# Address of the rectified values, and four changes of order, in a decoder block whose experts run on one core

## The chip, the core and the metric

The program runs on one core of a Trainium2 chip. The metric is the device time of one execution in microseconds (us). The core has five engines with instruction queues of their own: TensorE (PE in the profile, PEld for its weight loads), VectorE (DVE), ScalarE (ACT), GpSimd (POOL) and SyncE (SP, which issues DMAs here). They wait for each other by semaphores.

## The reference

What is computed, cut to its skeleton: a latent attention with three branches, a cross attention, and a mixture of eight experts that is computed densely, each behind a layer norm.

```python
x = layernorm(x + attn(x, ...))              # 8 x 256 x 256
x = layernorm(x + cross_attn(x, ctx, ...))
scores = x @ Wr + br                          # 8 experts
top, idx = top_k(scores, 2)
router = softmax(mask(top, idx))              # the other six enter as zeros
h = relu(einsum('btd,edh->bteh', x, W1) + b1) # all 8 experts, hidden 1024
y = einsum('bteh,ehd->bted', h, W2) + b2
x = layernorm(x + einsum('bte,bted->btd', router, y))
```

## The kernel before

The change touches the last stage, `expert_stage`, which takes the 2048 tokens as four groups of 512. A step `s` is one expert and one half of the tokens (16 steps), and has four quads; there are 64 quads `g`, `DENSE = 8` of which belong to the first expert. A quad computes four tiles of 128 hidden rows by 512 tokens in banks H0 to H3, and adds its share of the second matmul to banks Y0 to Y3, which gather four quads and are then read. Every product is made of three matmuls, since each operand is held as a high part and a remainder (`x_hi`, `x_lo`; `w_hi`, `w_lo`; `h_hi`, `h_lo`).

In the first eight quads (`hidden_dense`) the four tiles take 24 matmuls. In the other 56 (`hidden`) they take seven products of a Winograd scheme, 21 matmuls, whose operands are sums of weight quarters (`mix`, split into `mix_hi` and `mix_lo`) and differences of x (`dif_hi`, `dif_lo`). VectorE then forms the tiles from the products (`hidden_sums`, seven instructions), ScalarE rectifies each twice (`h_hi` and, in place, `h_sb`), and GpSimd subtracts to get `h_lo`. `outputs` on TensorE, 24 matmuls a quad, is issued one quad late: while quad g-1 is multiplied by its second weights, quad g goes through VectorE, ScalarE and GpSimd.

The order on each engine is written out by hand. On VectorE a loop over quads holds the sums and, after them, extra work at certain quads:

- At g = 0 to 3: the differences of x (`differences(p, which)`, 18 instructions for each p, in two blocks of nine), the remainder of the last 512 rows of x (`last_rows`), and the routing (`route`). `route` waits half way for an exponential that ScalarE makes after the tiles of quad 3. TensorE's `router` and first `outputs` wait for `last_rows`.
- At g % 4 == 0: `outputs(g // 4 - 1)` reads the four Y banks of the step that ended, with the routing weights (SCALAR_TENSOR_TENSOR, line 2224), and from the second expert on adds them to `total` (line 2238). TensorE starts the second matmul of the next step only when each bank has been read (`y_read`).
- At g % 8 in 6, 7, 0, 1: `high_slice`, three casts that make a quarter of the next expert's high weights (lines 2315 to 2317); GpSimd's `low_slice`, three subtractions, follows when they are done. At g = 16, 24, 32, 40, 48 and 56 the casts and the reading with additions fall at the same quad.

TensorE needs the first of the sums of quad g for the last of its seven products (`pe.wait_ge(sum_out, sums_of(g, 1))`).

At the end TensorE issues the second matmuls of the last two quads together, bank by bank, then turns `total` back (`turn_total`), and VectorE adds it to x, and normalises.

`placed` starts every tensor at a multiple of `LINE = 64` bytes, but `h_hi` and `h_lo` are allocated behind a filler of 32 bytes without it.

Of the kernel before, what the change touches and what calls it, by code (L numbers as in the profile page):

```python
# [8 lines left out]
F32R = mybir.dt.float32r  # L9
BF16 = mybir.dt.bfloat16  # L10
U8 = mybir.dt.uint8
ALU = mybir.AluOpType
# [3 lines left out]
P = 128  # L16
NB, T, C = 8, 256, 256
NT = T // P
NC = C // P
# [11 lines left out]
NTOK = NB * T  # L31
# [5 lines left out]
CH = 512  # L37
# [1879 lines left out]
def expert_stage(nc, outer, block, sh, ends, w, shares, out):  # L1917

    ctx = outer
    if True:  # L1920
        def sb(name, shape, dt=F32):
            return placed(nc, ctx, name, shape, dt)
# [8 lines left out]
        NQ = NHT // 2  # L1931
        STEPS = 2 * NE
        QUADS = STEPS * NQ
        DENSE = 2 * NQ
        RING = 2
# [12 lines left out]
        scT, b1, b2 = sh.turned, sh.b1, sh.b2  # L1948
        w_hi, w_lo, mix_hi, mix_lo = sh.w_hi0, sh.w_lo0, sh.mix_hi, sh.mix_lo
        h_sb = sb("h_sb", [P, 4, CH])  # L1950
        sb("half_line", [P, 8])
        h_hi = ctx.enter_context(nc.sbuf_tensor("h_hi", [P, RING, 4, CH], F32R))
        h_lo = ctx.enter_context(nc.sbuf_tensor("h_lo", [P, RING, 4, CH], F32R))
        dif_hi = sb("dif_hi", [P, 2, 4, CH], F32R)
        dif_lo = sb("dif_lo", [P, 2, 4, CH], F32R)
        mix = sb("mix", [P, MIX, CH])
# [3 lines left out]
        scaled = sb("scaled", [P, 2, CH])  # L1960
# [37 lines left out]

        def y_bank(g, b):

            return 4 * min(g, QUADS - 2) + b + 1

        def slice_after(g):

            e, q = (g - NQ - 2) // DENSE, (g - NQ - 2) % DENSE
            return (e + 1, q) if g >= NQ + 2 and q < NQ and e + 1 < NE else None
# [137 lines left out]
        def _(dve):  # L2144
            c = Chain(s_dve)

            def last_rows():
                for cc in range(NC):
                    f = ("x2T", cc)
                    dve.wait_ge(s_hi, cc + 1)  # L2150
                    dve.tensor_tensor(x_lo[:, cc, CH * LAST_ROWS:NTOK], pst[pre.bank(f)][:, :],
                                      x_hi[:, cc, CH * LAST_ROWS:NTOK].bitcast(F32), ALU.subtract
                                      ).then_inc(pre.free_sem(f), 1)
# [87 lines left out]
            def outputs(s):  # L2241
                if s == 0:
                    dve.wait_ge(s_b2, 16)
                else:
                    dve.wait_ge(total_done, 4 * s)
                dve.wait_ge(share_in[s % 2], 16 * (s // 2 + 1))
                output_pair(s, 0)
                output_pair(s, 1)
# [63 lines left out]
            def high_slice(e, q):  # L2312
                dve.wait_ge(y_part, y_bank(DENSE * (e - 1) + NQ + q, 3))
                cols, rows_ = slice(P * q, P * q + P), slice(C * q, C * q + C)
                dve.tensor_copy(quarters(w_hi)[:, :, cols], quarters(w_raw)[:, :, cols]).then_inc(w_high, 1)
                dve.tensor_copy(mix_hi[:, :, cols], mix[:, :, cols]).then_inc(w_high, 1)
                dve.tensor_copy(w_hi[:, 2:4, rows_], w_raw[:, 2:4, rows_]).then_inc(w_high, 1)
# [28 lines left out]
            for g in range(QUADS):  # L2346
                e, p, q = quad(g)
                if g >= DENSE:
                    hidden_sums(g)
                if g == 0:  # L2350
                    dve.wait_ge(*ends.rows_done)
                    differences(0, 0)
                if g == 1:
                    last_rows()
                    differences(0, 1)
                if g == 2:
                    route()
                if g == 3:
                    differences(1, 0)
                    differences(1, 1)  # L2360
                if q == 0 and g:
                    outputs(g // NQ - 1)
                if g % DENSE == NQ + 1 and e + 1 < NE:
                    mixed_weights(e + 1)
                if slice_after(g):
                    high_slice(*slice_after(g))
                if g == QUADS - 3:
                    add_turned(0)
                    add_turned(1)
                    dve.wait_ge(turn_read, 4)  # L2370
                    variances(range(0, TT))
                if g == QUADS - 2:
                    add_turned(2)
                    add_turned(3)
                    dve.wait_ge(turn_read, TILES2)
                    variances(range(TT, TILES2))
                    normalise(range(0, TT), 0)
# [4 lines left out]
            output_pair(last, 0)  # L2382
            dve.wait_ge(total_done, 4 * last + 2)
            output(last, 2).then_inc(y_read, 1)
            for group in (4, 5):
                add_turned(group)
            for t in range(TILES2, TILES2 + TT):
                dve.wait_ge(turn_read, t + 1)
                variances([t])
            output(last, 3).then_inc(y_read, 1)  # L2390
            for o in range(NC):
                dve.wait_ge(y_read, 4 * last + 2 + o + 1)
                dve.tensor_tensor(total[:, o, NTOK - CH:NTOK], total[:, o, NTOK - CH:NTOK], scaled[:, o, :], ALU.add
                                  ).then_inc(total_done, 1)
            for t in range(TILES2, TILES2 + TT):
                normalise([t], 2 + t - TILES2)
            for group in (6, 7):
# [9 lines left out]
        def _(pe):  # L2407
# [163 lines left out]
                    turn_total(group)  # L2571
                outputs([g - 1], range(2, 4))
            hidden(QUADS - 1)
            last = [QUADS - 2, QUADS - 1]
            outputs(last, range(3))
            pe.wait_ge(sum_out, sums_of(QUADS - 1, 7))
            pe.wait_ge(total_done, 4 * (STEPS - 1) + 2)
# [66 lines left out]
```

## Time and profile before

| | |
|---|---|
| three runs, median (lowest to highest) | 1704.68 us (1700.19 to 1710.17) |
| profiled execution, its own time | 1695.43 us |
| its span, first to last instruction | 1693.3 us |
| mean granted TensorE clock | 0.986 of full speed |
| busy: PE, DVE, POOL, ACT | 95%, 74%, 64%, 62% of the span |
| chain that ended last: PE, DVE, POOL, ACT, issue | 75%, 8%, 6%, 6%, 5% |

The span is the trace's own; the execution took 2.1 us more than it. TensorE is busy almost throughout, so an instruction of another engine matters only where TensorE stands still for it. The expert stage begins at about 974 us and fills the rest.

### The profile page before, as it was taken

The numbers are of one execution on the slowest core, as the hardware profiler recorded it, in microseconds if no ns is written. First come the engines' busy times: TensorE is split into PE (matmuls) and PEld (weight loads), VectorE is DVE, ScalarE is ACT, GpSimd is POOL, SyncE is SP. The second block draws the span as 40 slices with busy tenths as digits, with TensorE's granted clock in tenths as the row PEclk, the third lists the DMA queues.
The fourth block names the chain that finished last, engine by engine and source line by source line (L and its number), as shares of the span: only waits on it lengthen the run. The fifth ranks groups of instructions, "written<-read, shape, count | busy, mean of one in ns | idle before, by whom it ended". The sixth has DMA issues, their size and how long they took to land.

```text
span 1693.3 us, 31002 instructions
## 1 busy us (share of the span) xinstructions
PE 1609.9 (95%) x9777; PEld 1243.9 (73%) x9777; DVE 1247.9 (74%) x3965; ACT 1053.2 (62%) x3137; POOL 1088.8 (64%) x1520
## 2 busy tenths in 40 slices
PE   6899999999999999999998899999999999999995
PEld 5586786776777867767767478877777777777774
DVE  4668767877787678777776576578787878787866
ACT  1566847948758579478486644555555555555552
POOL 2566756847757567467475655758585858585853
PEclk9899999999999999999999899999999999999998
DMA  7203003012021030120211011101010110101001
GB/s 220 66 2 83 20 22 81 2 45 57 3 71 31 13 89 2 44 59 2 61 36 52 1 51 39 63 13 51 25 44 32 37 39 28 47 20 56 13 1 50
DMA packets 54946, 70.77 MB, mean 42 GB/s; under 512 B 12736, under 2 KB 41024, under 8 KB 54784
## 3 DMA queue, kind: packets, MB, share of 16 engines
q1 hardware_dynamic: 54064, 66.04, 13.8%
q10 hardware_dynamic: 720, 2.75, 0.5%
q8 instruction: 79, 1.29, 0.3%
q14 instruction: 83, 0.68, 0.1%
HBM read 37.23 MB, written 2.16 MB: 23 GB/s over the span
## 4 chain that ended last, share of the span: by engine, by line
PE 75%; DVE 8%; POOL 6%; ACT 6%; issue 5%; DMA 0%; DVEq 0%; POOLq 0%; ACTq 0%
PE ps_Y L2409 21%; PE ps_S L1452 17%; PE ps_H L2409 17%; PE ps_O L1452 5%; PE ps_X L1452 5%; PE ps_T L1681 5%; ACT pr L892 4%; POOL pr L728 3%; PE ps_T L1452 2%; PE ps_T L1801 1%; POOL rot L668 1%; PE ps_S L1801 1%; DVE sm L1363 1%; DVE h_sb L2325 1%; POOL rot L678 1%
## 5 line engine op out<-in xcount | busy, mean ns | idle before, releaser
L2089 POOL TENSOR_TENSOR h_lo<-h_sb,h_hi 128x512 fp32r<-128x512 f32 x256 | 376.0, 1492 | 186.4 <-ACT h_sb L2125 185.7
L693 POOL TENSOR_TENSOR pr<-pr,rden 128x128 f32<-128x128 f32 (+2 forms) x768 | 308.0, 438 | 83.6 <-DVE rden L1244 83.3
L892 ACT ACTIVATE pr<-sm,nmx 128x128 f32<-128x128 f32 (+2 forms) x768 | 311.6, 413 | 22.2 <-DVE nmx L1255 22.2
L2124 ACT ACTIVATE h_hi<-h_sb,b_sb 128x512 fp32r<-128x512 f32 x224 | 161.0, 719 | 169.8 <-DVE h_sb L2325 169.8
L728 POOL TENSOR_TENSOR pr<-pr,rden 128x256 f32<-128x256 f32 x256 | 150.9, 616 | 110.9 <-DVE rden L1244 110.8
L1255 DVE CUSTOM_DVE_ANT_0 sm<-ps_S,cmask 128x128 f32<-128x128 f32 (+2 forms) x768 | 192.6, 308 | 33.0 <-PE ps_S L1452 24.0
L2409 PE MATMUL ps_Y<-h_hi,w_hi 128*128 128x512 f32 x512 | 203.8, 398 | 5.9 <-POOL h_lo L2089 5.9
L2325 DVE TENSOR_TENSOR h_sb<-ps_H,part 128x512 f32<-128x512 f32 x168 | 116.0, 691 | 125.9 <-PE ps_H L2409 120.9
L2409 PE MATMUL ps_Y<-h_lo,w_hi 128*128 128x512 f32 x512 | 203.1, 397 | 0.0
L2409 PE MATMUL ps_Y<-h_hi,w_lo 128*128 128x512 f32 x512 | 202.9, 396 | 0.0
L946 ACT ACTIVATE pr<-sm,nmx 128x256 f32<-128x256 f32 x256 | 127.9, 502 | 50.6 <-DVE nmx L1363 50.4
L2125 ACT ACTIVATE h_sb<-h_sb,b_sb 128x512 f32<-128x512 f32 x224 | 158.8, 709 | 0.0
L892 ACT ACTIVATION_READ_ACCUMULATOR pr<-sm,nmx 128x1 f32 x768 | 148.7, 194 | 0.0
L1452 PE MATMUL ps_S<-kT_sb,qT_sb 96*128 96x320 f32 (+1 forms) x512 | 132.6, 381 | 0.0
L1681 PE MATMUL ps_T<-ident,pr 128*128 128x128 f32 x896 | 120.7, 275 | 11.0 <-DVE rot L1271 3.8
L1363 DVE CUSTOM_DVE_ANT_0 sm<-ps_S,sm 128x256 f32<-128x256 f32 x256 | 96.6, 417 | 45.9 <-issue 24.5
L1452 PE MATMUL ps_S<-latT_sb,qT_sb 128*128 128x128 f32 (+1 forms) x512 | 129.3, 335 | 0.9 <-DVE kT_sb L1233 0.9
L1681 PEld LDWEIGHTS ps_T<-ident,pr 128*128 128x128 f32 x896 | 100.9, 140 | 37.4 <-issue 24.0
L2409 PEld LDWEIGHTS ps_Y<-h_hi,w_hi 128*128 128x128 f32 x512 | 96.6, 189 | 29.9 <-POOL h_lo L2089 6.4
L2409 PEld LDWEIGHTS ps_Y<-h_hi,w_lo 128*128 128x128 f32 x512 | 96.7, 189 | 23.5
L2409 PEld LDWEIGHTS ps_Y<-h_lo,w_hi 128*128 128x128 f32 x512 | 96.7, 189 | 23.3
L1452 PEld LDWEIGHTS ps_S<-kT_sb,qT_sb 96*128 96x128 f32 x512 | 87.6, 191 | 20.9 <-issue 0.4
(308 smaller groups left out, 3737.0 us busy)
## 6 DMA issues: line engine op xcount, KB each, us to landing
qT_sb<-rot SPq DMA_DIRECT2D x256, 64.0 KB, 2.0
w_raw<-in_W SPq DMA_DIRECT2D x16, 1024.0 KB, 6.5
kT_sb<-rot SPq DMA_DIRECT2D x192, 64.0 KB, 2.0
share<-shares SPq DMA_DIRECT2D x16, 512.0 KB, 3.6
xin<-in_x SPq DMA_DIRECT2D x8, 256.0 KB, 2.8
cin<-in_ctx SPq DMA_DIRECT2D x8, 256.0 KB, 2.6
w_kw<-in_wink ACTq DMA_DIRECT2D x2, 768.0 KB, 6.0
w_ks<-in_selk SPq DMA_DIRECT2D x2, 768.0 KB, 5.7
```

The lines of the kernel that those rows point to most:

```text
L693: last = pool.tensor_tensor(p_, p_, rden[:, h % 2, n:n + 1].to_broadcast([P, width]), ALU.mult)
L728: last = pool.tensor_tensor(p_, p_, rden[:, h % 2, q:q + 1].to_broadcast([P, T]), ALU.mult)
L892: last = act.activation(pr[:, h % PR_SLOTS, a:a + width], sm[:, h % 2, a:a + width], ACT.Exp, bias=nmx[:, h % 2, n:n + 1], scale=-1.0, acc ...
L946: last = act.activation(prx[:, h % PR_SLOTS, T * q:T * q + T], smx[:, h % 2, T * q:T * q + T], ACT.Exp, bias=nmx[:, h % 2, q:q + 1], scale ...
L1255: ins = dve.tensor_tensor_reduce(out=sm[:, h % 2, a:a + width], in0=ps(f)[:, off:off + width], in1=cmask[:, m:m + width], scale=-ATT_SCALE ...
L1452: return pe.matmul(out, lhsT, rhs, start=start, stop=stop)
L1681: last = pe.transpose(ps(f)[:, dst:dst + P], p[:, a:a + P], ident[:, :])
L2089: pool.tensor_tensor(h_lo[:, g % RING, k, :], h_sb[:, k, :], h_hi[:, g % RING, k, :].bitcast(F32), ALU.subtract).then_inc(low_sb, 1)
L2124: act.activation(h_hi[:, g % RING, k, :], src, ACT.Relu, bias=bias)
L2125: act.activation(h_sb[:, k, :], src, ACT.Relu, bias=bias).then_inc(rect_sb, 1)
L2325: dve.tensor_tensor(out_, a, b, ALU.add).then_inc(sum_out, 1)
L2409: return pe.matmul(out_, lhsT, rhs, start=start, stop=stop)
```

## The change

It has four parts. `h_hi` and `h_lo` are placed like the other tensors; they and all tensors behind them (`dif_hi` to `total`) move. On VectorE `last_rows` moves to g = 0, `route` to g = 1, and the differences of the first half to g = 2. At quads with both, `high_slice` now stands ahead of `outputs`. At the end TensorE issues the second matmuls of quad 62 by themselves behind the products of quad 63, and VectorE's last readings and additions are interleaved otherwise.

```diff
--- before.py
+++ after.py
@@ -1948,9 +1948,8 @@
         scT, b1, b2 = sh.turned, sh.b1, sh.b2
         w_hi, w_lo, mix_hi, mix_lo = sh.w_hi0, sh.w_lo0, sh.mix_hi, sh.mix_lo
         h_sb = sb("h_sb", [P, 4, CH])
-        sb("half_line", [P, 8])
-        h_hi = ctx.enter_context(nc.sbuf_tensor("h_hi", [P, RING, 4, CH], F32R))
-        h_lo = ctx.enter_context(nc.sbuf_tensor("h_lo", [P, RING, 4, CH], F32R))
+        h_hi = sb("h_hi", [P, RING, 4, CH], F32R)
+        h_lo = sb("h_lo", [P, RING, 4, CH], F32R)
         dif_hi = sb("dif_hi", [P, 2, 4, CH], F32R)
         dif_lo = sb("dif_lo", [P, 2, 4, CH], F32R)
         mix = sb("mix", [P, MIX, CH])
@@ -1998,7 +1997,7 @@
 
         def y_bank(g, b):
 
-            return 4 * min(g, QUADS - 2) + b + 1
+            return 4 * g + b + 1
 
         def slice_after(g):
 
@@ -2348,22 +2347,22 @@
                 if g >= DENSE:
                     hidden_sums(g)
                 if g == 0:
+                    last_rows()
+                if g == 1:
+                    route()
+                if g == 2:
                     dve.wait_ge(*ends.rows_done)
                     differences(0, 0)
-                if g == 1:
-                    last_rows()
                     differences(0, 1)
-                if g == 2:
-                    route()
                 if g == 3:
                     differences(1, 0)
                     differences(1, 1)
-                if q == 0 and g:
-                    outputs(g // NQ - 1)
                 if g % DENSE == NQ + 1 and e + 1 < NE:
                     mixed_weights(e + 1)
                 if slice_after(g):
                     high_slice(*slice_after(g))
+                if q == 0 and g:
+                    outputs(g // NQ - 1)
                 if g == QUADS - 3:
                     add_turned(0)
                     add_turned(1)
@@ -2382,16 +2381,18 @@
             output_pair(last, 0)
             dve.wait_ge(total_done, 4 * last + 2)
             output(last, 2).then_inc(y_read, 1)
+            dve.wait_ge(y_read, 4 * last + 3)
+            dve.tensor_tensor(total[:, 0, NTOK - CH:NTOK], total[:, 0, NTOK - CH:NTOK], scaled[:, 0, :], ALU.add
+                              ).then_inc(total_done, 1)
             for group in (4, 5):
                 add_turned(group)
+            output(last, 3).then_inc(y_read, 1)
+            dve.wait_ge(y_read, 4 * last + 4)
+            dve.tensor_tensor(total[:, 1, NTOK - CH:NTOK], total[:, 1, NTOK - CH:NTOK], scaled[:, 1, :], ALU.add
+                              ).then_inc(total_done, 1)
             for t in range(TILES2, TILES2 + TT):
                 dve.wait_ge(turn_read, t + 1)
                 variances([t])
-            output(last, 3).then_inc(y_read, 1)
-            for o in range(NC):
-                dve.wait_ge(y_read, 4 * last + 2 + o + 1)
-                dve.tensor_tensor(total[:, o, NTOK - CH:NTOK], total[:, o, NTOK - CH:NTOK], scaled[:, o, :], ALU.add
-                                  ).then_inc(total_done, 1)
             for t in range(TILES2, TILES2 + TT):
                 normalise([t], 2 + t - TILES2)
             for group in (6, 7):
@@ -2571,7 +2572,8 @@
                     turn_total(group)
                 outputs([g - 1], range(2, 4))
             hidden(QUADS - 1)
-            last = [QUADS - 2, QUADS - 1]
+            last = [QUADS - 1]
+            outputs([QUADS - 2])
             outputs(last, range(3))
             pe.wait_ge(sum_out, sums_of(QUADS - 1, 7))
             pe.wait_ge(total_done, 4 * (STEPS - 1) + 2)
```

Three places in VectorE's program show the moves. The first is the start of the stage; `x_lo<-ps_Y` is `last_rows`, and rows on `mix` and `dif` are the differences. Of before:

```order
L2260 TENSOR_TENSOR mix<-x_hi,mix 128x512
L2260 TENSOR_TENSOR mix<-mix,x_lo 128x512 [waits dve_chain2]
L2272 CAST dif_hi<-mix 128x512 [waits dve_chain2]
L2274 TENSOR_TENSOR dif_lo<-mix,dif_hi 128x512 [waits dve_chain2]
L2151 TENSOR_TENSOR x_lo<-ps_Y,x_hi 128x512 [waits x_hi_last] x2
```

Of the changed kernel, the stage's first rows:

```order
L2150 TENSOR_TENSOR x_lo<-ps_Y,x_hi 128x512 [waits x_hi_last] x2
L2163 TENSOR_TENSOR part<-ps_Y,b_r 128x128 [waits pre_full_Y3]
L2169 TENSOR_TENSOR big<-part 128x1024 [waits consts2,pre_free_Y3]
L2170 TENSOR_TENSOR big<-part 128x1024
L2172 TENSOR_TENSOR big<-big,lower_73 128x1024 [waits dve_chain2]
```

and, six routing rows further on, where the routing ends:

```order
L2189 RECIPROCAL part<-part 128x16 [waits dve_chain2]
L2191 TENSOR_TENSOR part<-part 128x128 [waits dve_chain2]
L2195 COPY route_t<-part 128x128 [waits dve_chain2]
L2259 TENSOR_TENSOR mix<-x_hi 128x512 [waits x2_sb,route_done]
L2259 TENSOR_TENSOR mix<-x_lo 128x512
L2259 TENSOR_TENSOR mix<-mix 128x512 [waits dve_chain2]
L2271 CAST dif_hi<-mix 128x512 [waits dve_chain2]
```

The remainders of the last rows stood behind the first nine difference rows and now stand first; all 36 difference rows now stand behind the end of the routing (before, 18 of them stood ahead of it). The four readings of the Y banks of step 0 follow the last of the 36 in both kernels.

The second place is quad 16, which is like quads 24, 32, 40, 48 and 56; `scaled` holds what is read from a Y bank. Of before, from the last of the sums on:

```order
L2325 TENSOR_TENSOR h_sb<-h_sb,part 128x512
L2224 SCALAR_TENSOR_TENSOR scaled<-ps_Y,b_sb,share 128x512 [waits y_part,share_in_1,total_done]
L2224 SCALAR_TENSOR_TENSOR scaled<-ps_Y,b_sb,share 128x512 [waits y_part]
L2238 TENSOR_TENSOR total<-total,scaled 128x512 [waits y_read] x2
L2224 SCALAR_TENSOR_TENSOR scaled<-ps_Y,b_sb,share 128x512 [waits y_part,total_done]
L2224 SCALAR_TENSOR_TENSOR scaled<-ps_Y,b_sb,share 128x512 [waits y_part]
L2238 TENSOR_TENSOR total<-total,scaled 128x512 [waits y_read] x2
L2315 CAST w_hi_64<-w_raw 128x4x128 [waits y_part]
L2316 CAST mix_hi<-mix 128x3x128
L2317 CAST w_hi_64<-w_raw 128x2x256
L2325 TENSOR_TENSOR h_sb<-ps_H,part 128x512 [waits rectified_low,part_out,hidden_full_b]
```

Of the changed kernel:

```order
L2324 TENSOR_TENSOR h_sb<-h_sb,part 128x512
L2314 CAST w_hi_64<-w_raw 128x4x128 [waits y_part]
L2315 CAST mix_hi<-mix 128x3x128
L2316 CAST w_hi_64<-w_raw 128x2x256
L2223 SCALAR_TENSOR_TENSOR scaled<-ps_Y,b_sb,share 128x512 [waits y_part,share_in_1,total_done]
L2223 SCALAR_TENSOR_TENSOR scaled<-ps_Y,b_sb,share 128x512 [waits y_part]
L2237 TENSOR_TENSOR total<-total,scaled 128x512 [waits y_read] x2
L2223 SCALAR_TENSOR_TENSOR scaled<-ps_Y,b_sb,share 128x512 [waits y_part,total_done]
L2223 SCALAR_TENSOR_TENSOR scaled<-ps_Y,b_sb,share 128x512 [waits y_part]
L2237 TENSOR_TENSOR total<-total,scaled 128x512 [waits y_read] x2
L2324 TENSOR_TENSOR h_sb<-ps_H,part 128x512 [waits rectified_low,part_out,hidden_full_b]
```

The three casts have moved from behind the readings and additions to ahead of them. The last row is the first sum of quad 17, for which TensorE waits.

The third place is the end, from the last step's first readings on; rows on `x_79` from `ps_H` add the turned totals. Of before:

```order
L2224 SCALAR_TENSOR_TENSOR scaled<-ps_Y,b_sb,share 128x512 [waits y_part,share_in_1,total_done]
L2224 SCALAR_TENSOR_TENSOR scaled<-ps_Y,b_sb,share 128x512 [waits y_part]
L2238 TENSOR_TENSOR total<-total,scaled 128x512 [waits y_read] x2
L2224 SCALAR_TENSOR_TENSOR scaled<-ps_Y,b_sb,share 128x512 [waits y_part,total_done]
L2256 TENSOR_TENSOR x_79<-ps_H,x_79 128x256 [waits total_turned]
L2256 TENSOR_TENSOR x_79<-ps_H,x_79 128x256
L2256 TENSOR_TENSOR x_79<-ps_H,x_79 128x256 [waits total_turned]
L2256 TENSOR_TENSOR x_79<-ps_H,x_79 128x256
L2202 BN_STATS st_74<-x_79 128x6 [waits turned_read]
L2205 BN_AGGR mv_75<-st_74 128x2 [waits dve_chain2]
L2208 TENSOR_SCALAR ve_76<-mv_75 128x1 [waits dve_chain2]
```

Of the changed kernel:

```order
L2223 SCALAR_TENSOR_TENSOR scaled<-ps_Y,b_sb,share 128x512 [waits y_part,share_in_1,total_done]
L2223 SCALAR_TENSOR_TENSOR scaled<-ps_Y,b_sb,share 128x512 [waits y_part]
L2237 TENSOR_TENSOR total<-total,scaled 128x512 [waits y_read] x2
L2223 SCALAR_TENSOR_TENSOR scaled<-ps_Y,b_sb,share 128x512 [waits y_part,total_done]
L2385 TENSOR_TENSOR total<-total,scaled 128x512 [waits y_read]
L2255 TENSOR_TENSOR x_79<-ps_H,x_79 128x256 [waits total_turned]
L2255 TENSOR_TENSOR x_79<-ps_H,x_79 128x256
L2255 TENSOR_TENSOR x_79<-ps_H,x_79 128x256 [waits total_turned]
L2255 TENSOR_TENSOR x_79<-ps_H,x_79 128x256
L2223 SCALAR_TENSOR_TENSOR scaled<-ps_Y,b_sb,share 128x512 [waits y_part]
L2391 TENSOR_TENSOR total<-total,scaled 128x512 [waits y_read]
L2201 BN_STATS st_74<-x_79 128x6 [waits turned_read]
```

The first addition for the third bank moved ahead of the turned totals, and the reading and addition of the fourth moved ahead of the variances.

## Rows read from the trace of the kernel before

**Rows 1.** Stretches: us, busy PE, PEld, DVE, ACT, POOL (count), granted clock, DMA share, GB/s.

```profile
991.20:995.00 3.80, 0.11 (x1) 0.00 (x0) 3.73 (x6) 0.00 (x0) 1.59 (x1) 1.00 0.00 0
995.00:998.40 3.40, 3.30 (x8) 1.63 (x9) 3.30 (x6) 0.55 (x1) 0.00 (x0) 0.50 0.00 0
1060.00:1660.00 600.00, 591.93 (x2539) 473.67 (x2537) 470.63 (x629) 351.47 (x557) 428.07 (x306) 1.00 0.10 34
```

**Rows 2.** Waits of TensorE's weight loads, 965 to 1700 us: total, times, longest.

```profile
PEld ps_H L2409 <- DVE h_sb L2325: 13.6, 13, 1.2
PEld ps_Y L2409 <- POOL h_lo L2089: 6.4, 1, 6.4
```

**Rows 3.** Chain that ended last, 960 to 1130 us: start, length, what.

```profile
995.10 5.84 PE ps_Y L2409 x18
...
1010.62 5.47 PE ps_H L2409 x24
...
1038.35 5.60 PE ps_Y L2409 x24
...
1107.98 4.87 PE ps_H L2409 x21
```

**Rows 4.** Timeline of VectorE at the stage's start: start, length, instruction [idle before].

```profile
993.72 1.28 DVE L2151 TENSOR_TENSOR x_lo<-ps_Y,x_hi 128x512 fp32r<-128x512 f32 x2
...
1017.62 0.28 DVE L2188 TENSOR_REDUCE part<-part 128x16 f32<-128x128 f32 x1 [6.43 <-ACT part L2114]
...
1019.26 0.69 DVE L2260 TENSOR_TENSOR mix<-x_hi 128x512 f32<-128x512 f32 x1
...
1024.90 1.79 DVE L2260 TENSOR_TENSOR mix<-x_hi,mix 128x512 f32<-128x512 f32 x1
...
1034.68 1.41 DVE L2224 SCALAR_TENSOR_TENSOR total<-ps_Y,b_sb,share 128x512 f32<-128x512 f32 x2
```

**Rows 5.** Timeline of ScalarE there: the casts of the last rows' high part.

```profile
987.54 1.07 ACT L2108 CAST x_hi<-ps_Y 128x512 fp32r<-128x512 f32 x2
```

**Rows 6.** Timeline of VectorE at quads 12 (1116 us), 16 (1157), 22 (1222).

```profile
1116.35 3.48 DVE L2238 TENSOR_TENSOR total<-total,scaled 128x512 f32<-128x512 f32 x2
...
1157.79 1.40 DVE L2224 SCALAR_TENSOR_TENSOR scaled<-ps_Y,b_sb,share 128x512 f32<-128x512 f32 x2
1159.11 2.57 DVE L2238 TENSOR_TENSOR total<-total,scaled 128x512 f32<-128x512 f32 x2
...
1163.04 1.28 DVE L2238 TENSOR_TENSOR total<-total,scaled 128x512 f32<-128x512 f32 x2
...
1165.24 0.68 DVE L2325 TENSOR_TENSOR h_sb<-ps_H,part 128x512 f32<-128x512 f32 x1
...
1222.59 0.42 DVE L2315 CAST w_hi<-w_raw 128x512 fp32r<-128x512 f32 x1
...
1223.26 1.39 DVE L2317 CAST w_hi<-w_raw 128x512 fp32r<-128x512 f32 x1
```

**Rows 7.** Timeline of GpSimd at quads 16 and 22.

```profile
1165.41 1.28 POOL L2079 TENSOR_TENSOR w_lo<-w_raw,w_hi 128x512 fp32r<-128x512 f32 x1 [2.56 <-DVE w_hi L2317]
...
1227.01 1.29 POOL L2079 TENSOR_TENSOR w_lo<-w_raw,w_hi 128x512 fp32r<-128x512 f32 x1
```

**Rows 8.** Timeline of VectorE at the end, first the last normalisation ahead of it.

```profile
1666.93 1.38 DVE L2214 TENSOR_SCALAR x<-x,mv,rstd 128x256 f32<-128x256 f32 x4 [4.96 <-POOL rstd L2074]
```

**Rows 9.** Chain that ended last, 1650 us to the end.

```profile
1665.98 10.87 PE ps_Y L2409 x36
...
1676.94 0.75 DVE scaled L2224
...
1685.13 1.33 DVE x L2256 x4
```

**Rows 10.** Timeline of TensorE in a dense quad: the first and last of 21 matmuls.

```profile
980.04 0.39 PE L2409 MATMUL ps_H<-x_hi,w_hi 128*128 128x512 f32 x1
...
984.58 0.39 PE L2409 MATMUL ps_H<-x_hi,w_lo 128*128 128x512 f32 x1
```

## The prediction

> **What bounds the kernel now.** I read the stretches first. From 1060 to 1660 us TensorE is busy for 591.9 of 600 us [rows 1], so in the expert stage a change is worth what it adds to or takes from TensorE's standstills, or from its matmuls. The waits name the standstills: thirteen times it waits for the first sum of a quad, 13.6 us in all, and once, at the end, 6.4 us for the last remainder `h_lo` [rows 2]. The chain gives the price of matmuls: 24 of the first product of a dense quad take 5.47 us, 24 of the second 5.60, and the 21 of a later quad 4.87 [rows 3]. The other standstill is at the stage's start, where the clock falls as well: in the 3.8 us from 991.2 TensorE does almost nothing, and in the next 3.4 us its granted clock is half, that is 1.2 GHz instead of 2.4 [rows 1].
>
> **Part 1: the start of the stage.** Before, VectorE forms nine difference rows while GpSimd works, and gets to the remainders of the last rows at 993.72, although ScalarE had cast their high part at 987.54 to 988.6 [rows 4, 5]. TensorE needs them at 991.2 and starts at 995.10. Its first 18 matmuls take 5.84 us, which at 5.60 for 24 would be 4.20 [rows 3]. Now the remainders stand first: two rows of 0.64 us from about 988.2, done by 989.6, ahead of TensorE. The idle 3.8 and the slow 1.6 go: **-5.4 us**, and everything of TensorE, ScalarE and GpSimd up to quad 5 moves forward by this.
>
> But all 36 difference rows now stand behind the routing, and the routing cannot end earlier than by the same 5.4 us, since it waits for ScalarE, which makes the exponential after the tiles of quad 3 (a wait of 6.43 us) [rows 4]. Behind the differences VectorE reads the Y banks of step 0; TensorE's second matmuls of quad 4 wait for that. Before, 18 rows stood between: 1019.26 to 1034.68, 15.4 us; the first bank was read at 34.68 + 0.75 = 1035.4, and TensorE came at 1038.35 [rows 3, 4], so there was a margin of 2.9 us. Now 36 rows stand between. Priced like the 18 (both halves meet one set of four subtractions on GpSimd), the new rows add 15.4: a **stall of 15.4 - 2.9 = 12.5 us**. Bounds: the first nine rows, with GpSimd idle, took 5.64 us (1019.26 to 1024.90) [rows 4], so 18 cost at least 11.3 and the stall is at least 8.4; above, a row beside GpSimd takes 1.79 and one alone 0.69 (1024.90 and 1019.26), but GpSimd runs dry when TensorE stands, so I allow four more such meetings than the 18 had, 4.4 us, and a stall of 16.9. I take 12.5.
>
> After it the clock will be low again. The 3.8 us idle cost 1.6; the 5.9 at the end cost 10.87 us for 36 matmuls instead of 8.40 [rows 9], 2.5. I take **2.0**. Part 1: -5.4 + 12.5 + 2.0 = **+9.1 us**, from +4.6 to +13.5. What follows (mixed weights, casts of quads 6 and 7) is tied to TensorE and shifts with it.
>
> **Part 2: casts ahead of the readings.** It matters at quads 16, 24, 32, 40, 48 and 56; at quad 8 the readings carry no additions and wait for TensorE anyway. Before, at quad 16, from the last sum (1157.79) to the first sum of quad 17 (1165.24) VectorE has 7.45 us of work: two readings 1.32, two additions 2.6, two readings 1.3, two additions 1.2, three casts 1.0 [rows 6]. TensorE is already waiting for that first sum. The casts are cheap there because GpSimd has just finished; its three subtractions for the weights start behind them, at 1165.41 [rows 7]. Moved ahead, the casts stand where those of quad 22 stand, beside GpSimd's `h_lo`: 1222.59 to 1224.57, 2.0 us. And GpSimd then goes straight on with the weights' remainders, as it does at 1227.01 [rows 6, 7], so that the additions meet a busy GpSimd: the first two at the 3.5 of quad 12, of the last two one at 1.4 and one at 0.6 [rows 6]. New sum: 2.0 + 1.3 + 3.5 + 1.3 + 2.0 = 10.1, or 2.7 more. TensorE waits for it one for one: **6 x 2.7 = +16.2 us**. Bounds: additions as now and only the casts dearer, +1.0 each, 6; all four additions at 1.75, +4.2 each, 25.
>
> **Part 3: the end.** The 5.9 us in which TensorE waits for `h_lo` take the 24 second matmuls of quad 62 (5.60), so from 1665.98 only 18 are left instead of 36, at full clock: 4.2 instead of 10.87 us [rows 9]. TensorE is then 6.7 us early, but VectorE is not quite. From the third reading of the last step (1676.94) to the last adding of turned totals (1685.13) it works without a break [rows 9], and the new order keeps the same instructions. It can begin them when the normalisation (1666.93 + 1.38 = 1668.3, bound to GpSimd's root [rows 8]), two readings of 0.75 and two additions of 1.28 are done: 1671.0. TensorE's turnings (0.9 us from 1671.0) and its last six matmuls fit beside that. So **-5.9 us**; bounds -4.5 (TensorE hands over late twice) and -6.7.
>
> **Part 4: the address.** `h_hi` and `h_lo` begin 32 bytes behind a multiple of 64, and the second matmuls, which stream them, take 5.60 us for 24, against 5.47 for those that stream x, which begins at one [rows 3]. Otherwise the two streams are alike in size and count. No row shows h at another address, so the bounds are nothing and the fastest row: 20 intervals of x matmuls in 4.54 us, 0.227 each [rows 10], for every matmul of the stage. That would take 45 x 0.227 = 10.2 instead of 10.47 us a quad and 10.9 instead of 11.07 in a dense one: 12 us over 43 and 8 quads, since in the 13 quads with waits VectorE sets the pace. I take the nearest row, h as x in the same quads: 0.12 x 51 = **-6.1 us**. The products of the later quads, which mix x and differences, stay at 4.87.
>
> The Trainium skill speaks against this part (SBUF — State Buffer, Specifications): lines there are 16 bytes wide, and 32 bytes off is still a whole line, so by it the matmuls would read no more lines than they need. By that rule part 4 is 0 and the sum +19.4.
>
> **Sum.** 9.1 + 16.2 - 5.9 - 6.1 = +13.3 us. The profiled execution took 1695.4, so its like would take 1708.7; the median of the runs shown is 9.3 us above that execution, and I forecast against it: 1704.7 + 13.3 = **1718 us**. On one side 0.5%, 8.5 us, is about what a measurement of this kernel can tell from no change.
>
> **Rivals.**
> - *The address does nothing* (second matmuls stay at 5.60). For it: the differences begin at a multiple of 64, and the products that stream them with x run at 4.87 for 21, 0.232, hardly better than h. Against: the same-quad rows. +19.4: 1724.
> - *The address helps every stream*, at 0.227. For it: all tensors behind h move too. Against: no such quad is seen. 13.3 + 6.1 - 12 = +7.4: 1712, no change by the bound.
> - *Not slower, since the casts cost little in their new place.* Quad 16 and its like; if the additions cost what they do now, the delay is 1.0 and not 2.7 each, and the sum is 13.3 - 10.2 = +3.1: 1708. It decides as soon as the delay is under 1.9 us a quad (3.0 below nothing without part 2, 11.5 to go, over six). For it: the additions of quad 16 got 2.6 for two even beside GpSimd. Against: quad 12's took 3.5.
> - *The clock falls at those six quads too.* The wait there grows to about 3.5 us, near the 3.8 that was followed by half the clock [rows 1]. Against: the waits of 1.2 us now leave it alone [rows 1, 2]. 6 x 1.6 = +9.6 more: 1727.
> - *Cheap casts and every stream faster*: -2.8, 1702.
>
> **How the numbers follow.** Forecast 35%, address without effect 19%, every stream 13%, cheap casts 19%, clock 8%, the last 6%. The range that holds 8 in 10 is 1699 to 1729: below it lie only the last rival's better half and cheap casts with a shorter stall, above it the clock case with the upper bounds. The forecast's own range is 1709 to 1727 by the bounds of part 1 and 2. Slower by over 0.5% (above 1713.2): 25 of the forecast's points, 17 of the second, 4, 2 and 8 of the next three: 0.56. Faster (below 1696.2): 7 points of cheap casts, 6 of the last: 0.13. The rest, 0.31, is within 0.5%.
>
> **What the profile after would show.** No wait for `x_lo` and full clock behind the third dense quad; a wait of about 12 us for VectorE's reading of step 0 ahead of the second matmuls of quad 4, and half the clock after it; six waits for the first sum of 3 to 4 us at quads 17, 25 and so on beside seven unchanged ones; at the end TensorE without the 5.9 us, turning totals about 6 us earlier; 24 second matmuls of a dense quad in 5.47. The prediction is wrong if the differences find gaps that I did not see ahead of the reading, if the casts first leave the first sum no later, or if all products quicken.

## The result and the profile after

The changed kernel takes **1722.4 us** (median of four runs, 1717.2 to 1730.0) against 1704.6 for the kernel before (1700.2 to 1710.2): a ratio of **1.0106, 95% interval 1.0056 to 1.0157**. It is slower by about 1%, and by the direction and nearly by the amount that I forecast (1718). Two terms of the sum were far off, though, in opposite directions.

The profiled execution of the kernel after takes 1719.72 us, its span 1717.6. I read it in the order of the prediction. First the waits of TensorE's weight loads from 965 to 1710 us, as in [rows 2]:

```profile
PEld ps_H L2410 <- DVE h_sb L2324: 26.5, 6, 4.5
PEld ps_Y L2410 <- issue: 13.3, 1, 13.3
```

The thirteen waits for a quad's first sum have become six long ones, the 6.4 us for `h_lo` at the end is down to 1.0, and a wait of 13.3 us is new. The waits of the matmuls themselves (PE) are a little shorter than those of the weight loads ahead of them, and from here on I give those. The first line is of before, the other two of after:

```profile
PE ps_H L2409 <- DVE h_sb L2325: 8.0, 13, 0.8
```

```profile
PE ps_H L2410 <- DVE h_sb L2324: 24.0, 6, 4.0
PE ps_Y L2410 <- DVE total L2223: 12.9, 1, 12.9
```

So each of the six waits is 4.0 us long, and the new one, 12.9 us, is for VectorE's reading of step 0.

The chain that ended last, from 960 to 1130 us, against [rows 3]:

```profile
997.10 4.11 PE ps_Y L2410 x18
...
1050.92 7.86 PE ps_Y L2410 x24
...
1080.54 4.76 PE ps_H L2410 x21
1085.30 5.44 PE ps_Y L2410 x24
```

The 18 matmuls at the start run without the slow clock (4.11 us instead of 5.84). The 24 second matmuls of quad 4 begin 13 us after TensorE is free for them, and take 7.86 us. And every matmul of a later quad is quicker: 21 in 4.76 instead of 4.87, 24 in 5.44 instead of 5.60. VectorE's timeline at the start, against [rows 4]:

```profile
992.62 1.29 DVE L2150 TENSOR_TENSOR x_lo<-ps_Y,x_hi 128x512 fp32r<-128x512 f32 x2 [6.77 <-ACT x_hi L2107]
...
1017.65 0.28 DVE L2187 TENSOR_REDUCE part<-part 128x16 f32<-128x128 f32 x1 [6.26 <-ACT part L2113]
...
1019.90 0.69 DVE L2259 TENSOR_TENSOR mix<-x_lo 128x512 f32<-128x512 f32 x1
...
1050.02 1.41 DVE L2223 SCALAR_TENSOR_TENSOR total<-ps_Y,b_sb,share 128x512 f32<-128x512 f32 x2
```

The remainders wait for ScalarE only. The 36 difference rows lie between 1019.3 and 1050.0, and TensorE waits for the reading behind them. The stretches at this stall and at the second of the six waits (columns as in [rows 1]):

```profile
1037.60:1050.90 13.30, 0.42 (x2) 0.01 (x1) 12.89 (x18) 1.63 (x3) 4.30 (x3) 0.66 0.00 0
1050.90:1055.50 4.60, 4.58 (x11) 3.63 (x12) 4.09 (x7) 0.00 (x0) 0.00 (x0) 0.50 0.30 104
...
1264.00:1268.00 4.00, 0.00 (x1) 0.00 (x0) 3.96 (x7) 0.01 (x1) 2.20 (x2) 0.89 0.33 99
1268.00:1273.90 5.90, 5.89 (x14) 4.69 (x15) 5.69 (x9) 4.59 (x8) 3.47 (x3) 0.50 0.07 23
```

TensorE stands still, and then works at half its clock, 1.2 GHz: behind the stall, and behind each of the six waits too. What VectorE does ahead of the first of the six, against [rows 6]:

```profile
1169.85 0.42 DVE L2314 CAST w_hi<-w_raw 128x512 fp32r<-128x512 f32 x1
...
1170.52 1.39 DVE L2316 CAST w_hi<-w_raw 128x512 fp32r<-128x512 f32 x1
1171.83 1.39 DVE L2223 SCALAR_TENSOR_TENSOR scaled<-ps_Y,b_sb,share 128x512 f32<-128x512 f32 x2
1173.15 3.42 DVE L2237 TENSOR_TENSOR total<-total,scaled 128x512 f32<-128x512 f32 x2
1176.60 1.41 DVE L2223 SCALAR_TENSOR_TENSOR scaled<-ps_Y,b_sb,share 128x512 f32<-128x512 f32 x2
1177.93 1.86 DVE L2237 TENSOR_TENSOR total<-total,scaled 128x512 f32<-128x512 f32 x2
1179.72 0.68 DVE L2324 TENSOR_TENSOR h_sb<-ps_H,part 128x512 f32<-128x512 f32 x1
```

From the last sum to the next quad's first it has 9.87 us of work (1169.85 to 1179.72), where it had 7.45. GpSimd's timeline beside it, against [rows 7]:

```profile
1170.18 4.14 POOL L2088 TENSOR_TENSOR h_lo<-h_sb,h_hi 128x512 fp32r<-128x512 f32 x3 [1.02 <-ACT h_sb L2124]
1174.28 1.74 POOL L2078 TENSOR_TENSOR w_lo<-w_raw,w_hi 128x512 fp32r<-128x512 f32 x1
```

**Where the time went.** To compare kernels I take marks from TensorE's timeline and the page: the first product of the expert stage, the first products of quads 8 and 63, and the span's end. The attention ahead of the first mark has the same code in all kernels, so its length is left out here. The kernels in the lower rows are the experiments of the next section.

| kernel | first product at | to quad 8 | quad 8 to 63 | quad 63 to end | first product to end |
|---|---|---|---|---|---|
| before | 973.7 | 92.3 | 589.0 | 38.3 | 719.6 |
| after | 979.5 | 100.9 | 604.6 | 32.6 | 738.1 |
| address alone | 979.2 | 91.1 | 574.6 | 37.6 | 703.3 |
| casts back | 973.8 | 100.9 | 574.6 | 32.7 | 708.2 |
| 18 rows ahead | 986.3 | 91.0 | 604.3 | 32.6 | 727.9 |
| 18 rows ahead, casts back | 985.7 | 91.0 | 574.6 | 32.7 | 698.3 |
| casts alone | 986.6 | 92.3 | 615.4 | 38.7 | 746.4 |
| GpSimd held | 984.5 | 101.1 | 585.3 | 32.7 | 719.1 |
| rows inside the routing | 980.6 | 89.7 | 574.5 | 32.6 | 696.8 |
| all moved | 975.3 | 85.6 | 573.4 | 32.6 | 691.6 |
| differences at 64 | 979.1 | 100.9 | 611.5 | 32.8 | 745.2 |
| h at 32 | 972.3 | 101.6 | 613.3 | 32.7 | 747.7 |

The stage became 18.5 us longer, and its parts can be read off: the address -16.3 (703.3 - 719.6), the start +9.8 (100.9 - 91.1), the casts +30.0 (604.6 - 574.6), the end -5.0 (32.6 - 37.6). They add up to +18.5. The other 5.8 us of the two profiled executions lie in the attention.

### The profile page after: what moved, and what is told of

Its sections match the earlier page's. It is cut to its first block, busy times and chain, and to the rows that moved or that the text cites. A ratio compares the mean times of both kernels' runs of the same rounds, so it can differ in the third digit from the quotient of the medians.

```text
span 1717.6 us, 31002 instructions
## 1 busy us (share of the span) xinstructions
PE 1612.6 (94%) x9777; PEld 1258.7 (73%) x9777; DVE 1220.7 (71%) x3965; ACT 1053.4 (61%) x3137; POOL 1086.0 (63%) x1520
## 4 chain that ended last, share of the span: by engine, by line
PE 70%; DVE 12%; issue 6%; POOL 6%; ACT 6%; DMA 0%; DVEq 0%; POOLq 0%; ACTq 0%
PE ps_Y L2410 18%; PE ps_S L1452 17%; PE ps_H L2410 15%; PE ps_X L1452 5%; ACT pr L892 5%; PE ps_O L1452 5%; PE ps_T L1681 4%; POOL pr L728 3%; PE ps_T L1452 2%; PE ps_T L1801 1%; DVE h_sb L2324 1%; POOL rot L668 1%; DVE scaled L2223 1%; DVE mix L2259 1%; DVE total L2237 1%
## 5 line engine op out<-in xcount | busy, mean ns | idle before, releaser
L2410 PE MATMUL ps_Y<-h_hi,w_hi 128*128 128x512 f32 x512 | 206.4, 403 | 13.5 <-DVE total L2223 12.9
L1681 PEld LDWEIGHTS ps_T<-ident,pr 128*128 128x128 f32 x896 | 100.9, 140 | 37.5 <-issue 24.0
L2410 PEld LDWEIGHTS ps_Y<-h_hi,w_hi 128*128 128x128 f32 x512 | 99.9, 195 | 35.9 <-issue 13.3
L2410 PEld LDWEIGHTS ps_Y<-h_lo,w_hi 128*128 128x128 f32 x512 | 100.0, 195 | 21.3
```

The costliest lines, as they stand in the source:

```text
L1681: last = pe.transpose(ps(f)[:, dst:dst + P], p[:, a:a + P], ident[:, :])
L2410: return pe.matmul(out_, lhsT, rhs, start=start, stop=stop)
```

## The experiments

Each ratio is to runs of the kernel before that were made beside the experiment; their medians were 1698.4 to 1700.2 us.

**Address alone.** The kernel before, with this edit only:

```diff
-        sb("half_line", [P, 8])
-        h_hi = ctx.enter_context(nc.sbuf_tensor("h_hi", [P, RING, 4, CH], F32R))
-        h_lo = ctx.enter_context(nc.sbuf_tensor("h_lo", [P, RING, 4, CH], F32R))
+        h_hi = sb("h_hi", [P, RING, 4, CH], F32R)
+        h_lo = sb("h_lo", [P, RING, 4, CH], F32R)
```

> The kernel before with the address edit alone (h_hi and h_lo begin at a multiple of 64 bytes, and all tensors behind them move with them). Theory (the address quickens every product of the expert stage, also those that stream x and differences): 24 second matmuls take 5.44 us instead of 5.60 and the 21 first ones of a later quad 4.76 instead of 4.87; with 0.27 us a quad over 43 quads and 0.2 over eight that is -13 us, and if it is this edit that ended the seven waits at quads 12, 20 and so on, up to 7 more: 1685 to 1692 beside a before of 1704.5. Rival (my prediction: only the matmuls that stream h gain): 5.44 or 5.47 for 24, 4.87 for 21 as before, and -6 to -8 us: 1697 to 1698. Rival (the quicker products come from the order of the vector engine's work and not from the address): 5.60 and 4.87, 1704.

Measured: 1690.3 us, ratio 0.9929 (0.9902 to 0.9957); from first product to end -16.3 us. The waits of TensorE (PE) fall from thirteen to six, and its chain shows the quick products:

```profile
PE ps_H L2408 <- DVE h_sb L2324: 9.6, 6, 1.6
```

```profile
1080.61 4.76 PE ps_H L2408 x21
1085.37 5.44 PE ps_Y L2408 x24
```

So the theory holds: the address alone quickens every product and ends the seven waits. The six waits that are left grew from 0.8 to 1.6 us, since TensorE is there earlier and VectorE is not. That takes back part of the gain: from product to product of the quads 8 to 63, the seven quads whose wait ended are 1.03 us shorter each (their quicker products included), the six with a longer wait 0.62 us longer, and the other 42 about 0.26 shorter.

**Which address.** Two kernels made from the one after. In the first the differences begin 64 bytes behind a multiple of 128 (as they did before) and h at a multiple of 128; in the second h begins 32 bytes behind a multiple of 64 and the differences at a multiple of 128.

```diff
+        sb("line", [P, 16])
         dif_hi = sb("dif_hi", [P, 2, 4, CH], F32R)
```

> The kernel after, with the differences and what lies behind them begun at an odd multiple of 64 bytes, as in the kernel before; h_hi and h_lo stay at a multiple of 128. Theory (what slowed every product is that the rectified values began 32 bytes off a multiple of 64): 24 second matmuls in 5.44 us, 21 first ones in 4.76, as in the kernel after. Rival (multiples of 128 count): the 21 first ones, of which 12 stream differences, take 4.80 us or more, the 24 second ones 5.44.

```diff
-        h_sb = sb("h_sb", [P, 4, CH])
-        h_hi = sb("h_hi", [P, RING, 4, CH], F32R)
-        h_lo = sb("h_lo", [P, RING, 4, CH], F32R)
+        h_hi = ctx.enter_context(nc.sbuf_tensor("h_hi", [P, RING, 4, CH], F32R))
+        h_lo = ctx.enter_context(nc.sbuf_tensor("h_lo", [P, RING, 4, CH], F32R))
+        h_sb = sb("h_sb", [P, 4, CH])
```

> The kernel after, with h_hi and h_lo begun 32 bytes off a multiple of 64 again; the differences stay at a multiple of 128 as in the kernel after. Theory (h at such an address slows its own matmuls and the ones behind them): 24 second matmuls in 5.58 to 5.60 us and 21 first ones in 4.84 to 4.88. Rival (each product is slowed by the address of its own operand): 5.60 and 4.76. Rival (it was the differences' address that slowed the later quads): 5.47 and 4.76 in later quads.

Measured, one run each: 1726.7 and 1722.1 us; the stage is 7.1 and 9.6 us longer than in the kernel after. The chain of the first and that of the second:

```profile
1080.17 4.88 PE ps_H L2411 x21
1085.05 5.49 PE ps_Y L2411 x24
```

```profile
1084.51 4.79 PE ps_H L2410 x21
1089.30 5.60 PE ps_Y L2410 x24
```

With only the differences off (and the tensors behind them, which these matmuls do not use), the 21 are slow and the 24 nearly quick; with only h off it is the other way round. So the operand's own address counts, and 64 bytes off a multiple of 128 is as bad as 32 off one of 64. My theory for the first kernel, that multiples of 64 are enough, fell. What each loses on the other side (0.05 and 0.03) is a tail: TensorE's timeline of the second kernel, where the 24 with h end at 1094.74, has

```profile
1094.74 0.39 PE L2410 MATMUL ps_H<-x_hi,w_hi 128*128 128x512 f32 x1
...
1095.90 0.39 PE L2410 MATMUL ps_H<-dif_hi,mix_lo 128*128 128x512 f32 x1
...
1097.94 0.39 PE L2410 MATMUL ps_H<-dif_hi,mix_lo 128*128 128x512 f32 x1
```

The first five matmuls behind h still take 0.232 each (1.16 for five), the next nine 0.227 (2.04). In the first kernel it is the first ten behind the differences: 0.232 each from 1084.88 (2.32 for ten), then 0.226 for the next fourteen (3.17). Why the slowness outlasts its operand, and how long, these runs don't tell.

In both kernels all thirteen waits are back, seven of them of the kind of quad 12; in the second all tensors that VectorE works on begin at multiples of 128, as in the kernel after, so it is not VectorE's own addresses that bring them. VectorE's timeline at quad 12 with the address alone, and in the kernel with the differences off:

```profile
1118.73 0.75 DVE L2223 SCALAR_TENSOR_TENSOR scaled<-ps_Y,b_sb,share 128x512 f32<-128x512 f32 x1 [0.15 <-PE ps_Y L2408]
1119.40 2.39 DVE L2237 TENSOR_TENSOR total<-total,scaled 128x512 f32<-128x512 f32 x2
```

```profile
1129.99 3.49 DVE L2238 TENSOR_TENSOR total<-total,scaled 128x512 f32<-128x512 f32 x2
```

In the first the pair begins just ahead of GpSimd's second `h_lo` (at 1119.42), and its first addition takes 0.68 us; in the other it begins 0.06 us behind it (1129.93), and that addition takes 1.80, as before, where it was 0.07 behind (1116.35 after 1116.28). It is so at all seven quads in every trace of this document: where the lead is there (0.02 to 0.04 us) the waits are gone, and where the additions begin 0.04 to 0.09 behind they are there. That the lead ended the seven waits fits all of this; no run moved it alone.

**The casts.** The order of the casts was first undone in the kernel after, then done alone in the kernel before (the same lines the other way round):

```diff
-                if slice_after(g):
-                    high_slice(*slice_after(g))
                 if q == 0 and g:
                     outputs(g // NQ - 1)
+                if slice_after(g):
+                    high_slice(*slice_after(g))
```

> The kernel after, with the casts of the next weights behind the readings again (part 2 undone alone). Theory (casts first give six waits of 4.0 us, and each wait is followed by half a clock for about 6 us of work): six waits of 1.2 us or less and no half clock between 1100 and 1650 us: -17 us of waits and -14 to -17 of clock, 1688 to 1692. Rival (only the waits belong to the casts; the clock falls for another reason): half clock stays at the six places, -17 us, 1705.

> The kernel before with part 2 alone (the casts of the next weights ahead of the readings). From the first product of the expert stage to the end of the span the kernel before takes 719.6 us. Theory (the casts' order alone makes waits long enough for the clock to fall): TensorE stands 3.5 us at six places instead of 1.1, the clock is half at these places afterwards, and with 2.4 us of standing and 2.6 of slow clock at each the stage takes 745 to 750 us. Rival (it takes the quicker products of the other address too, which lengthen the waits by 0.85 us): 3.5 us at six places, full clock, 734 us, which is what my prediction of 16.2 us for this part comes to.

Casts back: 1686.4 us, ratio 0.9932 (0.9906 to 0.9958), 30.0 us less between quads 8 and 63. Its waits of TensorE from 1100 to 1660 us, and the stretch from 1060 to 1640:

```profile
PE ps_H L2410 <- DVE h_sb L2324: 9.6, 6, 1.6
```

```profile
1060.00:1640.00 580.00, 570.39 (x2512) 470.04 (x2511) 457.50 (x604) 346.65 (x550) 430.90 (x305) 1.00 0.10 34
```

The waits are 2.4 us shorter each (14.4 in all), and the granted clock is 1.00 throughout, where the kernel after has 0.97. What is left, 30.0 - 14.4 = 15.6 us, is the slow clock. The theory holds; that the waits would be 1.2 or less was wrong, since the address had lengthened them. Casts alone: 1735.2 us in one run, 26.4 us more between quads 8 and 63 than before. From 1100 to 1660 us twelve waits are left, six of 3.2 us and six of 0.5, and half clock stands behind each of the six long ones, so the casts make the clock fall without the address too. The waits, and the stretches behind the first and the third of the long ones:

```profile
PE ps_H L2409 <- DVE h_sb L2325: 22.1, 12, 3.2
```

```profile
1182.30:1185.70 3.40, 3.40 (x10) 2.68 (x9) 3.37 (x8) 2.09 (x4) 1.97 (x2) 0.54 0.00 0
1359.80:1366.60 6.80, 6.33 (x15) 4.98 (x16) 6.15 (x10) 5.04 (x8) 3.92 (x3) 0.52 0.11 40
```

**GpSimd held.** The kernel after, casts still first, but in quads 16, 24 and so on GpSimd takes the weights' remainders only when the additions are over:

```diff
                 if slice_after(g):
+                    if g % NQ == 0:
+                        pool.wait_ge(total_done, g)
                     low_slice(*slice_after(g))
```

> The kernel after, with GpSimd made to wait, in quads 16, 24 and so on, until the four additions behind the readings are over before it subtracts the next weights' remainders; the vector engine's order stays, casts first. Theory (the six waits are the additions meeting GpSimd's subtractions): the additions cost 0.7 us each instead of 1.72, 1.77, 1.26 and 0.68, and the waits of 4.0 us fall to 1.2 to 2.2 us, with little or no half clock behind them. Rival (the casts themselves, ahead of the readings and beside GpSimd's remainder of h, are the loss): the waits stay above 3 us.

Measured: 1706.2 us in one run; quads 8 to 63 take 19.3 us less than after. Waits, and VectorE at quad 16:

```profile
PE ps_H L2412 <- DVE h_sb L2326: 13.9, 6, 2.3
```

```profile
1175.05 0.42 DVE L2316 CAST w_hi<-w_raw 128x512 fp32r<-128x512 f32 x1
...
1178.35 2.32 DVE L2239 TENSOR_TENSOR total<-total,scaled 128x512 f32<-128x512 f32 x2
...
1182.04 1.28 DVE L2239 TENSOR_TENSOR total<-total,scaled 128x512 f32<-128x512 f32 x2
1183.24 0.68 DVE L2326 TENSOR_TENSOR h_sb<-ps_H,part 128x512 f32<-128x512 f32 x1
```

The stretch of work is 8.19 us (1175.05 to 1183.24), against 9.87 after and 7.44 with the casts back. So of 2.43 us of delay 1.68 come from additions that meet GpSimd's subtractions for the weights. The other 0.75 stays: the third cast, now beside `h_lo`, takes 1.39 us where it took 0.41 with the casts back, and the first two additions 2.32 where they took 2.56. The waits, 2.3 us, are a little over the 1.2 to 2.2 of the theory, the rival is out, and half clock still follows four of the six.

**The differences.** In the kernel after, 18 rows ahead of the routing:

```diff
                 if g == 0:
                     last_rows()
-                if g == 1:
-                    route()
-                if g == 2:
                     dve.wait_ge(*ends.rows_done)
                     differences(0, 0)
+                if g == 1:
                     differences(0, 1)
+                if g == 2:
+                    route()
```

> The kernel after, with the 18 difference rows of the first half between the last rows' remainders and the routing, where the vector engine otherwise waits for the scores and the exponential. Theory (the stall of 12.9 us is the work that stands behind the routing): the stall ends or is under 2 us, the half clock after it goes with it, the early start of the last rows stays: -13 to -15 us against the kernel after, 1707 to 1709. Rival (the routing is pushed back by the 18 rows as far as these are taken from behind it): a stall of 5 us or more stays, -8 us at most, 1714 or more.

Measured: 1711.7 us, ratio to before 1.0076 (1.0051 to 1.0101); the stall is gone and the stage 10.2 us shorter than after. The gain lies between the theory (13 to 15) and the rival (8 at most), and the rival was partly right: the rows hold up the routing, and TensorE, which needs its bank, waits for the first instruction of it, with half clock behind:

```profile
PE ps_Y L2410 <- DVE part L2163: 3.0, 1, 3.0
```

Both repairs together:

> The kernel after with both repairs: the first half of the differences ahead of the routing, the casts behind the readings. Theory (the parts add up): start -5.4, end -5.9, address -13 and up to -7 for the seven waits, no stall, no long waits: 1673 to 1681. Rival (the quicker products run into the vector engine, which then sets the pace): waits for the first sum in many quads, 1685 or more.

Measured: 1685.0 us, ratio 0.9915 (0.9896 to 0.9934). In the stage the repairs add up: 738.1 - 10.2 - 30.0 = 697.9, measured 698.3. The time misses the expected band (1673 to 1681). The stage is 21.3 us shorter than before, where the theory asked for 24 or more: the 3 us wait and its half clock eat up the early start, so that quad 8 comes no sooner than with the address alone (91.0 and 91.1). And in the profile the attention took 12 us more than in that of before.

**Better versions.** Nine rows ahead of the routing and nine inside it, ahead of the reading of the exponential; casts back:

```diff
+                differences(0, 1)
                 dve.wait_ge(s_exp, 1)
```

> The kernel after, with casts behind the readings, nine difference rows between the last rows' remainders and the routing, and the other nine inside the routing, where the vector engine waits 7 us for the exponential. Theory (the differences cost nothing where the vector engine waits anyway): neither the stall of 12.9 us nor the wait of 3.0 us for the bank of the routing that 18 rows ahead of it made, nor half a clock after it; the expert stage 4 to 5 us shorter than the 686.7 of the kernel with 18 rows ahead: 681 to 684 us from its first product to its last matmul. Rival (nine rows ahead of the routing still hold it up, or the exponential comes sooner): a wait of 2 us or more there, 686 or more.

Measured: 1680.1 us, ratio 0.9891 (0.9867 to 0.9915). By the measure of the expectation the stage takes 685.3 us, between the two. Five of the nine rows inside the routing meet GpSimd (1.4 to 1.8 us each), so the routing's end is late: TensorE waits 2.0 us for it and 1.5 for the reading of step 0. The last kernel starts from it: the nine rows inside the routing go behind it, the 18 of the second half behind the readings of step 0, and the casts that stood with the readings go into the next quad's sums, behind the second of them (the first two lines below):

```diff
+                if g % DENSE == 1 and slice_after(g - 1):
+                    high_slice(*slice_after(g - 1))
...
                 if q == 0 and g:
                     outputs(g // NQ - 1)
+                if g == 4:
+                    differences(1, 0)
+                    differences(1, 1)
...
-                if slice_after(g):
+                if slice_after(g) and g % DENSE:
                     high_slice(*slice_after(g))
```

> The kernel after with three moves on the vector engine: nine difference rows ahead of the routing, nine behind it, and the 18 of the second half behind the readings of step 0; and in quads 8, 16, 24 and so on the casts stand behind the second sum of the next quad, past the first sum for which TensorE waits. Theory (the vector engine's work costs time only where TensorE waits for what stands behind it): no wait of over 1 us at the start of the stage, six waits of 0.6 us instead of 1.6, and 686 to 690 us from the first product to the end of the span, against 696.8 with the rows inside the routing. Rival (the casts amid the sums hold up the later sums, and GpSimd behind them): waits of TensorE elsewhere in quads 17 to 18, 693 us or more.

Measured: **1678.9 us, ratio 0.9865 (0.9829 to 0.9901)**, faster than both kernels. The stage takes 691.6 us, between the theory and the rival. At its start no wait is left; of the casts only part of the gain came, for the six waits of 1.6 us have become twelve of 0.5, the second of each pair ahead of quad 18, where the rival looks for them:

```profile
PE ps_H L2412 <- DVE h_sb L2324: 6.4, 12, 0.6
```

## Why the prediction was right, and where not

**Part 1 (forecast +9.1, measured +9.8).** Each step came as written: no wait for `x_lo`, 36 rows behind the routing, TensorE stopped at the second matmuls of quad 4 for 12.9 us where 12.5 was forecast, and 2.4 us of slow clock (7.86 - 5.44) where 2.0 was. The 5.4 us of the early start show where nothing takes them back: with all moved, quad 8 comes 5.5 us sooner than with the address alone (85.6 and 91.1).

**Part 2 (forecast +16.2, measured +30.0).** The place, the six quads and the cause were right: VectorE's work grew by 2.4 us a quad where I had 2.7, mostly from additions that meet GpSimd. The step that failed is the price of such a wait: "one for one" put the clock behind it at nothing. TensorE did wait one for one, and then it worked at half its clock. My rival "the clock falls at those six quads too" came true, with 15.6 us where it priced 9.6. I had priced it at 1.6 a quad from the row behind 3.8 us of standstill, and given it 8%, because waits of 1.2 us leave the clock alone; but my own sum made these waits nearly 4 us long, as long as the standstill that [rows 1] shows with half clock behind it.

**Part 3 (forecast -5.9, measured -5.0).** Inside its bounds, and by the steps that were forecast. The chain at the end of the kernel after:

```profile
1695.93 3.03 PE ps_Y L2410 x12
...
1700.98 0.76 DVE scaled L2223
```

VectorE's third reading begins 5.05 us after TensorE's last second matmuls could start, where I had 5.02 (1671.0 after 1665.98) and the kernel before 10.96 [rows 9].

**Part 4 (forecast -6.1, measured -16.3).** The failed step is "the products of the later quads stay at 4.87". I took x and differences for well placed, since the differences began at a multiple of 64. They did not begin at one of 128, and the edit moved them too, being behind h. The rival "every stream" had the right size of 0.227, and -12 us. Neither I nor a rival saw the rest: I put the 13 quads with waits at nothing, and seven of them became 1.03 us shorter (-7.2), six 0.62 longer (+3.7). The Trainium skill's lines of 16 bytes (SBUF — State Buffer, Specifications) would make this part nothing; the measurement decides against that: 5.60 and 5.44 us for the same 24 matmuls, by the address alone.

**The sum.** Parts 2 and 4 missed by 13.8 and 10.2 us in opposite directions; that the total of +13.3 came near the measured +18.5 of the stage (+17.8 by the medians) is in part luck. The forecast's own range, 1709 to 1727, is also narrower than the bounds of parts 1 and 2 added up, which give 1703 to 1731; the measured 1722 lies in both. What was sound is that two shifts of VectorE's work cost more than the end and the address gave.

## What to carry to other kernels

Moving a step ahead delays all that then stands behind it, and costs time where the engine that bounds the kernel waits for one of these instructions. Find that instruction first. Put other work where its engine waits anyway, if nothing that the bounding engine needs is held up by it. Price a wait of the bounding engine together with the clock behind it: here waits of 4.0 us cost 2.6 us more, and behind those of 1.6 the clock stayed full; of six waits of 2.3 us, four had half clock behind them. When an edit changes an address, work out the addresses of all that lies behind it in the memory, and measure which multiple counts.

## What the runs showed of the hardware

- A matmul of 512 columns that streams an operand whose rows begin at a multiple of 128 bytes takes 0.227 us; one whose operand begins 32 bytes off a multiple of 64, or 64 off one of 128, 0.233, and the first five (behind h) or ten (behind the differences) matmuls that follow still 0.232. Other offsets were not measured.
- A VectorE addition of 128x512 takes 0.68 us when it begins 0.02 us ahead of a GpSimd subtraction, and 1.80 when it begins 0.06 us behind. VectorE's reading of a Y bank and `share` takes 0.75 us (1118.73) although GpSimd is at work beside it (from 1118.17), and no less where GpSimd stands still (0.75 at 1676.94, [rows 9]). The Trainium skill (GPSIMD Engine Reference, Specifications) names contention with those VectorE instructions that have two inputs in SBUF, or that run in a two-port mode; the trace agrees, the additions having two and the reading one.
- The attention is the same code in all kernels, and the first product behind it began anywhere from 972.3 to 986.6 us in the profiles. In that of after, two stretches inside it run at half clock; in that of before, none does at these places. The first line is of after, the second of before:

```profile
505.90:512.70 6.80, 6.80 (x42) 4.75 (x42) 1.89 (x11) 3.81 (x12) 3.51 (x6) 0.50 0.38 92
```

```profile
505.90:512.70 6.80, 6.80 (x60) 3.95 (x56) 4.20 (x23) 5.99 (x19) 4.51 (x8) 1.00 0.38 90
```

TensorE is busy in both. What starts such a stretch, and whether a kernel's own layout has part in it, stays open; it is why I compared the stages and not only the times.
